# Last layer norms moved into the attention steps by tiles, and the second routing split 8 and 8, in a two-layer attention and expert kernel

## The edit

The statistics, moments and scalings of the last layer norm are made tile by tile inside the attention steps (`tile_stats`, `tile_moments`, `tile_apply`); groups 0 and 1 are normed by step 31. The last tile's transposed heads and its projection go to columns 128 to 383 of bank 7 rather than to bank 5. TensorE leaves its loop at step NS + 2, and the last values, outputs, transposes and router products follow in a written-out order; the four groups are turned into banks 4, 6, 0 and 1. The calls of `keep_busy` at steps 33 to 36 go, and four multiplications stand between the last groups. The second routing is cut into tiles 0 to 7 and 8 to 15, the first batch placed ahead of the last group's logits. The copy of the last group out of PSUM follows the first batch's exponentials.

```diff
--- before.py
+++ after.py
@@ -37,7 +37,7 @@
 SKIP = 2 * TOP * TOK
 NX = 8
 EW = ET + 1
-KEEP_AT = {2: 1, 3: 1, 5: 1, 6: 1, 33: 1, 34: 1, 35: 1, 36: 1}
+KEEP_AT = {2: 1, 3: 1, 5: 1, 6: 1}
 NW = 4
 ROUND = 1.5 * 2.0 ** 23
 LN_EPS = 1e-5
@@ -360,13 +360,15 @@
 
 
         spec_b, kv_b, q_b, att_b = bank[0:2], bank[2:4], bank[4], bank[5:7]
-        turn_b = {(r, g): bank[g % 2] if r == 2 else bank[7] for r in range(PT) for g in range(NG)}
+        turn_b = {(r, g): bank[7] for r in range(2) for g in range(NG)}
+        turn_b[2, 0], turn_b[2, 1], turn_b[2, 2], turn_b[2, 3] = bank[4], bank[6], bank[0], bank[1]
         turn_b[0, 1], turn_b[1, 3] = bank[6], bank[5]
         up_b, spread_b, acc_b, logit_b = bank[0:2], bank[2:4], bank[4:6], [bank[7], bank[3]]
         last_logit_b = bank[2]
         side_b = bank[6]
         s_b, prbT_b, o_b, ot_b, y_b = [bank[4], bank[6]], bank[0:2], bank[2:4], bank[7], bank[5]
         NS = 2 * NT
+        y_at = [y_b[:, 0:2 * P]] * (NT - 1) + [ot_b[:, P:3 * P]]
         QUERY, KEY = 0, 1
         rank_b, rows_b = bank[6], bank[4]
         ext_b, eup_b, ey_b = bank[0:2], bank[2:4], bank[6:8]
@@ -720,7 +722,7 @@
                 act.wait_ge(oT_ready, t + 1)
                 if t >= 2:
                     act.wait_ge(y_ready, t - 1)
-                copy(oT[:, t % 2], y_b[:, 0:P]).then_inc(oT_copied, 1)
+                copy(oT[:, t % 2], y_at[t][:, 0:P]).then_inc(oT_copied, 1)
 
             for n in range(NS + 6):
                 if n < NS:
@@ -737,13 +739,16 @@
                     copy_turned(1, 3)
                 if n == 4:
                     copy_whole(NG + 3, y_b)
+                if n == NS + 2:
+                    copy_turned(2, 0)
                 if n >= 7 and n % 2 == 1:
                     copy_oT((n - 7) // 2)
 
-            for g in range(NG):
-                copy_turned(2, g)
-            exp_logits(2, 0, NT - GT)
-            exp_logits(3, NT - GT, NT)
+            copy_turned(2, 1)
+            copy_turned(2, 2)
+            exp_logits(2, 0, NT // 2)
+            copy_turned(2, 3)
+            exp_logits(3, NT // 2, NT)
             nc.scalar.activation(table_s[:, 1:2], table_s[:, 0:1], ACT.Gelu)
 
             def copy_exT(i):
@@ -1015,11 +1020,31 @@
                 dve.wait_ge(y_ready, t + 1)
                 if t % GT == 0:
                     dve.wait_ge(crow_added, t // GT + 1)
-                nc.vector.tensor_tensor(X[:, t, :], X[:, t, :], y_b[:, P:P + D], ALU.add).then_inc(y_added, 1)
-
-            early_norms = {
-                NS: (norm_stats, 0), NS + 2: (norm_stats, 1), NS + 4: (norm_apply, 0), NS + 5: (norm_apply, 1),
-                NS + 6: (norm_stats, 2), NS + 7: (norm_stats, 3)}
+                nc.vector.tensor_tensor(X[:, t, :], X[:, t, :], y_at[t][:, P:P + D], ALU.add).then_inc(y_added, 1)
+
+            def tile_stats(t):
+                n = normed_by(3, t // GT) - 1
+                dve.wait_ge(y_added, t + 1)
+                dve.wait_ge(xn_ready, n - 1)
+                step(nc.vector.bn_stats(stats[:, n % 2, t % GT, :], X[:, t, :]))
+
+            def tile_moments(t):
+                n = normed_by(3, t // GT) - 1
+                settle()
+                last = nc.vector.bn_aggr(mv[:, n % 2, t % GT, :], stats[:, n % 2, t % GT, :])
+                if t % GT == GT - 1:
+                    last.then_inc(stats_ready, 1)
+
+            def tile_apply(t):
+                n = normed_by(3, t // GT) - 1
+                dve.wait_ge(stats_ready, n + 1)
+                dve.wait_ge(rstd_ready, n + 1)
+                last = nc.vector.tensor_scalar(xn3[:, t // GT, t % GT, :], X[:, t, :], mv[:, n % 2, t % GT, 0:1],
+                                               rstd[:, n % 2, t % GT:t % GT + 1], ALU.subtract, ALU.mult)
+                if t % GT == GT - 1:
+                    last.then_inc(xn_ready, 1)
+
+            apply_at = {20: 0, 22: 1, 24: 2, 26: 3, 28: 4, 29: 5, 30: 6, 31: 7}
 
             def attend(n):
                 m = n - 4
@@ -1050,11 +1075,12 @@
                                             orec[:, m % 2].unsqueeze(3).to_broadcast([P, HB, 2, DK]), ALU.mult).then_inc(o_ready, 1)
                 if n >= 9 and n % 2 == 1:
                     add_heads((n - 9) // 2)
-                if n in early_norms:
-                    work, g = early_norms[n]
-                    if work is norm_stats:
-                        dve.wait_ge(y_added, min(NT, (g + 1) * GT))
-                    work(3, g)
+                if n in apply_at:
+                    tile_apply(apply_at[n])
+                if n >= 11 and n % 2 == 1:
+                    tile_stats((n - 11) // 2)
+                if n >= 12 and n % 2 == 0:
+                    tile_moments((n - 12) // 2)
 
             scale_hidden(UNITS - 2)
             attend(0)
@@ -1068,15 +1094,21 @@
             norm_stats(2, NG - 1)
             attend(2)
             norm_apply(2, NG - 1)
-            for n in range(3, NS + 8):
+            for n in range(3, NS + 4):
                 attend(n)
-
-
-            for g in range(2, NG):
-                norm_apply(3, g)
-            for k, lo, hi in ((2, 0, NT - GT), (3, NT - GT, NT)):
-                logit_differences(k, 1, lo, hi)
-                route(k, 0.0, lo, hi)
+            norm_apply(3, 2)
+            add_heads(NT - 2)
+            tile_stats(NT - 3)
+            add_heads(NT - 1)
+            tile_stats(NT - 2)
+            tile_stats(NT - 1)
+            for t in range(NT - GT, NT):
+                tile_moments(t)
+            logit_differences(2, 1, 0, NT // 2)
+            norm_apply(3, 3)
+            route(2, 0.0, 0, NT // 2)
+            logit_differences(3, 1, NT // 2, NT)
+            route(3, 0.0, NT // 2, NT)
 
 
             def row(v, n):
@@ -1290,8 +1322,8 @@
                     pe.wait_ge(att_added, 2)
                 if (r, g) == (1, 3):
                     pe.wait_ge(group_added, NG)
-                if r == 2 and g >= 2:
-                    pe.wait_ge(xT_ready, n - 1)
+                if (r, g) == (2, 0):
+                    pe.wait_ge(sdif_ready, NS)
                 for t in range(GT):
                     last = nc.tensor.transpose(turn_b[r, g][:, t * P:(t + 1) * P], xn_at(r + 1, g)[:, t, :], id_s[:, :])
                 last.then_inc(turned, 1)
@@ -1300,8 +1332,8 @@
                 pe.wait_ge(ld[f"gate{f}"], 16)
                 pe.wait_ge(xT_ready, r * NG + g + 1 if f else (g // HG + 1) * HG)
                 for j in range(g * GT, (g + 1) * GT):
-                    last = mm((last_logit_b if (f, g) == (1, 3) else logit_b[f])[:, j * NE:(j + 1) * NE], xT[:, j * P:(j + 1) * P], gate_s[f][:, :])
-                if g == NG - 1 or g == (NG - 2 if f else HG - 1):
+                    last = mm((last_logit_b if f and g >= HG else logit_b[f])[:, j * NE:(j + 1) * NE], xT[:, j * P:(j + 1) * P], gate_s[f][:, :])
+                if g in (HG - 1, NG - 1):
                     last.then_inc(logits_ready[f], 1)
 
             transform(0)
@@ -1463,17 +1495,17 @@
 
             def turn_values(t):
                 pe.wait_ge(o_ready, 2 * t + 2)
-                if t >= 1:
+                if 1 <= t < NT - 1:
                     pe.wait_ge(y_added, t)
-                nc.tensor.transpose(y_b[:, 0:P], osb[:, t % 2].rearrange("p f j h d -> p (f j h d)"),
+                nc.tensor.transpose(y_at[t][:, 0:P], osb[:, t % 2].rearrange("p f j h d -> p (f j h d)"),
                                     id_s[:, :]).then_inc(oT_ready, 1)
 
             def outputs(t):
                 pe.wait_ge(oT_copied, t + 1)
-                mm(y_b[:, P:P + D], oT[:, t % 2], wo_s[:, :]).then_inc(y_ready, 1)
+                mm(y_at[t][:, P:P + D], oT[:, t % 2], wo_s[:, :]).then_inc(y_ready, 1)
 
             pe.wait_ge(hid_ready, UNITS)
-            for n in range(NS + 6):
+            for n in range(NS + 2):
                 if n in KEEP_AT:
                     if n >= 2:
                         pe.wait_ge(prbT_copied, min(NS, n - 1))
@@ -1501,12 +1533,20 @@
                     outputs((n - 7) // 2)
 
             turn_group(2, 0)
+            turn_values(NT - 2)
+            turn_values(NT - 1)
+            outputs(NT - 2)
             turn_group(2, 1)
+            outputs(NT - 1)
+            keep_busy(prbT_b[1][:, :], 1)
             logits(1, 2, 0)
             logits(1, 2, 1)
-            for g in range(2, NG):
-                turn_group(2, g)
-                logits(1, 2, g)
+            turn_group(2, 2)
+            keep_busy(prbT_b[1][:, :], 1)
+            logits(1, 2, 2)
+            keep_busy(prbT_b[1][:, :], 2)
+            turn_group(2, 3)
+            logits(1, 2, 3)
 
 
             pe.wait_ge(sel_ready, 1)
```

## The computation

```python
# third stage: heads of 8 columns
scores = jnp.einsum('bhqd,bhkd->bhqk', Q, K) * DK ** (-0.5)
scores = jnp.where(mask == 0, -jnp.inf, scores)
attn = jax.nn.softmax(scores, axis=-1)
out = jnp.einsum('bhqk,bhkd->bhqd', attn, V)
out = out.transpose(0, 2, 1, 3).reshape(q.shape[0], q.shape[1], D)
x = x + out @ Wo.T + bo
# fourth stage: layer norm, then two of eight experts for each token
xf = layernorm(x).reshape(-1, C)
logits = jnp.einsum('nc,ec->ne', xf, router_w)
probs = jax.nn.softmax(logits, axis=-1)
top_w, top_i = jax.lax.top_k(probs, TOP_K)
top_w = top_w / jnp.sum(top_w, axis=-1, keepdims=True)
comb = jnp.einsum('nk,nke->ne', top_w, jax.nn.one_hot(top_i, E, dtype=xf.dtype))
h = jax.nn.gelu(jnp.einsum('nc,ech->enh', xf, w1), approximate=False)
y = jnp.einsum('enh,ehc->enc', h, w2)
x = x + jnp.einsum('ne,enc->nc', comb, y)
```

## Baseline

| what | us |
|---|---|
| median of 3 runs | 408.29 (407.81 to 408.53) |
| the profiled execution, its own time | 407.57 |
| span of the profiled execution | 405.8 |
| busy: PE / PEld / DVE / ACT / POOL | 331.4 / 241.0 / 232.1 / 176.3 / 137.6 |
| mean granted TensorE clock | 0.938 of full |

### Profiler output for the unedited kernel

One profiled execution on the slowest core, in us unless ns is written; L12 is line 12 of the kernel. 1 busy time (PEld: TensorE's weight loads), 2 busy tenths in 40 slices (PEclk: granted clock), 3 DMA queues, 4 the chain that ended last, 5 costly groups with the idle time before them and its releaser, 6 DMA issues.

```text
span 405.8 us, 8114 instructions
## 1 busy us (share of the span) xinstructions
PE 331.4 (82%) x2737; PEld 241.0 (59%) x2737; DVE 232.1 (57%) x704; ACT 176.3 (43%) x350; POOL 137.6 (34%) x170
## 2 busy tenths in 40 slices
PE   1998989889999999999999998711798887888710
PEld 1656557457666676664566665611498877777710
DVE  2737699497744624377677778589433333323206
ACT  8345423532484364445777773210044333333205
POOL 4111020120644521411200002202477777777730
PEclk9999999999999999999999999655699999999965
DMA  7910000000121332567333200200011111111236
GB/s 216 374 27 2 0 0 2 1 2 0 40 78 33 102 102 77 165 203 219 92 93 91 71 2 27 78 1 0 22 53 53 49 50 50 47 51 43 53 76 240
DMA packets 27177, 29.25 MB, mean 72 GB/s; under 512 B 4961, under 2 KB 21543, under 8 KB 26754
## 3 DMA queue, kind: packets, MB, share of 16 engines
q1 hardware_dynamic: 24642, 24.08, 19.3%
q0 software_dynamic: 2496, 4.66, 4.3%
HBM read 21.38 MB, written 7.80 MB: 72 GB/s over the span
## 4 chain that ended last, share of the span: by engine, by line
PE 26%; DVE 10%; issue 9%; POOL 8%; DMA 5%; ACT 1%; POOLq 0%; SPq 0%; DVEq 0%; ACTq 0%
PE bank L1187 18%; POOL arena L582 6%; PE bank L1444 5%; POOL expert_out L596 2%; DMA expert_out<-arena,to_i 2%; PE bank L1462 2%; DMA arena<-normed,from_i 2%; DVE shared L1137 1%; DMA shared<-expert_out 1%; PE bank L1296 1%; DVE X L1176 1%; DVE X L1181 1%; DVE shared L1134 1%; DVE stats L788 1%; DVE CT L805 0%
## 5 line engine op out<-in xcount | busy, mean ns | idle before, releaser
L602 ACT ACTIVATE arena<-bank 128x128 f32<-128x128 f32 (+1 forms) x71 | 23.1, 352 | 86.5 <-PE bank L1531 58.3
L545 POOL TENSOR_SCALAR veps<-mv 128x4 f32<-128x4 f32 x16 | 4.0, 252 | 151.2 <-DVE mv L791 151.0
L582 POOL DMA_INDIRECT arena<-normed,from_i x39 | 38.6, 989 | 19.6 <-issue 11.0
L596 POOL DMA_INDIRECT expert_out<-arena,to_i x39 | 39.3, 1008 | 11.9 <-issue 10.4
L1187 PE MATMUL bank<-arena 128*128 128x128 f32 x312 | 41.5, 276 | 0.0
L1187 PE MATMUL bank<-w_s,arena 128*128 x312 | 41.2, 275 | 0.0
L1187 PE MATMUL bank<-W,spec 128*128 128x128 f32 (+1 forms) x128 | 38.3, 443 | 1.8 <-ACT arena L602 1.8
L1171 DVE COPY arena<-bank 128x128 f32<-128x128 f32 x39 | 11.4, 291 | 48.4 <-DMA expert_out<-arena,to_i 35.3
L1187 PEld LDWEIGHTS bank<-w_s,arena 128*128 128x128 f32 x312 | 38.0, 192 | 0.1
L1187 PEld LDWEIGHTS bank<-arena 128*128 128x128 f32 x312 | 37.8, 191 | 0.0
L1187 PE MATMUL bank<-xT,up_s 128*128 128x512 f32 x72 | 37.7, 605 | 0.0
(11 more groups left out here) (204 smaller groups left out, 639.8 us busy)
## 6 DMA issues: line engine op xcount, KB each, us to landing
w_s<-in_w SPq DMA_DIRECT2D x2, 1024.0 KB, 5.4
shared<-expert_out SPq DMA_DIRECT2D x8, 256.0 KB, 5.1
stack<-w_s SPq DMA_DIRECT2D x8, 192.0 KB, 2.7
shared<-stack SPq DMA_DIRECT2D x16, 96.0 KB
stack<-arena SPq DMA_DIRECT2D x8, 192.0 KB, 4.6
arena<-stack SPq DMA_DIRECT2D x16, 96.0 KB
w_s<-in_w SPq DMA_DIRECT2D x2, 768.0 KB, 8.4
X<-in_x_t SPq DMA_DIRECT2D x4, 256.0 KB, 6.9
```

What stands on the lines that cost most here:

```text
L582: nc.gpsimd.indirect_dma_start(ex[:, i % NX], None, normed[:, :], bass.IndirectOffsetOnAxis(ap=from_i[:, i:i + 1], axis=0)).then_inc(ex_lo ...
L596: nc.gpsimd.indirect_dma_start(expert_out[:, :], bass.IndirectOffsetOnAxis(ap=to_i[:, i:i + 1], axis=0), ey[:, i % 4], None, bounds_check= ...
L602: return nc.scalar.activation(dst, src, ACT.Copy)
```

## On the chip

Change in run time: -1.4%.

The kernel after takes 402.46 us (median of 4 runs, 402.19 to 402.80) against 408.05 us of the kernel before (4 runs beside it): a ratio of 0.9861, 95% interval 0.9846 to 0.9876, or 5.6 us less. Its profiled execution took 402.59 us with a span of 400.8 us; the mean granted clock is 0.953.

The account below looks back on a forecast made before the run. TensorE was taken to fill the attention steps, with the gain in the chain behind them: selection at 263.5 against 270.11, 6.6 us less, minus 0.6 for slips and gaps, giving 402.3 us, range 400.3 to 405.5.

Parts of the forecast that it names:

- The attention steps would lengthen by 0.3 us at most: Attention steps: tile norms, about 0.5 us a step in steps 20 to 31, about fill idle time; 0.3 us longer at most.
- The last moments at 252.6 and the first logits at 254.0: Behind the steps: last moments 2.9 us earlier, at 252.6; logits of groups 0 and 1 (1.97 us) there by 254.0.
- The first batch of eight tiles in 3.5 us: Second routing: first batch estimated at 3.5 us, between the 12-tile and 4-tile batches, while TensorE turns and multiplies the last groups.
- The last logits off the path, and a selection at 263.5: Behind the steps: 1.85 us of half-clock products leave the path; second batch adds about 4.3 us; selection at 263.5, against 270.11.
- A gain of 6.6 us, less 0.6 for what I did not see: Whole kernel: earlier selection saves 6.6 us, placement and experts unchanged; 0.6 taken off for slipping steps and unseen gaps.
- The clock as the doubt: were it to fall at 254, only 2 us would be gained: Behind the steps: clock falling as early as 254 puts last logits near 263.6; only 2 us gained (406).
- The strongest way to a slower kernel, steps grown by 0.4 us each: Attention steps: queued norm work delays differences and divisions in 21 steps; 8.4 us lost against 6.6, about 410; slower given 0.04.

## Looking back

### Why the prediction was right, and which of its steps missed

The main cause of the 5.6 us is that two parts of the change work only together: the last layer norm made by tiles inside the attention steps, and TensorE's new order behind them. The early norms alone gave 0.7 us (407.36 against 408.05; 1.6 us by the profile), and the new order, banks and routing without the early norms gave nothing that can be measured (407.31 against 408.18). Even the upper ends of the two 95% intervals, 1.6 and 1.7 us, add up to only 3.3. With both the kernel takes 402.46. In the kernel before, the chain of waits behind the steps went through VectorE's group statistics, whose last moments closed 79.8 us after the first maxima of the attention steps (76.5 in the kernel after), through the scalings, and through turnings and products at half clock. With the early norms alone VectorE is free and waits (1.15 us for an output and 2.63 us for the logits, both of TensorE, and 1.54 us for GpSimd's reciprocal roots), while TensorE's outputs still come one after the other through one bank. With the order alone TensorE waits 2.22 us for the first normed group, and the granted clock is 0.57 in that stretch.

The second of these parts is itself several changes. Measured one by one are the last tile's own part of PSUM, the split of the routing and the four new multiplications (below). What is left, TensorE's written-out order and the removal of the four old `keep_busy` multiplications from steps 33 to 36, was only changed together. With the early norms alone those old multiplications, 1.02 us each, still stood between the last outputs, so how much of the gain is the order's and how much theirs is open.

Step by step:

- *The attention steps would lengthen by 0.3 us at most.* Nearly right. From the first to the last maxima it is 66.7 us before and 67.1 after, 0.4 more, although VectorE went from 7.83 to 9.18 us busy in the ten from 230 to 240. That is about 0.3 us a step there, less than the 0.5 forecast. Its added work went into the idle time before the turned heads; TensorE stayed at ten of ten. The Trainium skill's page "Perfetto Trace Analysis", under "Optimization Strategy", says that stretches with different limits can be interleaved. The trace agrees: the norms cost about 0.4 us inside the steps, where TensorE sets the pace, and came off a stretch that VectorE set.
- *The last moments at 252.6 and the first logits at 254.0.* Measured 252.66 and 254.1, of which 0.4 us is the later start of this profile; counted from the first maxima the moments came 3.3 us earlier than before, against 2.9 forecast. The 1.97 us taken for the first products at full clock was a little off: in the kernel before the clock was already falling at their end, and at full clock they take 1.85.
- *The first batch of eight tiles in 3.5 us.* Measured 3.51 (255.53 to 259.04); the second batch with its differences and exponential took 4.36 us against 4.3 forecast.
- *The last logits off the path, and a selection at 263.5.* This is the step that missed. The last products no longer ran at half clock (1.03 us rather than 1.85), but they stayed on the path: I had the last logits ready before the first batch ended at 259.04, and they came at 260.4, while VectorE stood 1.49 us. The term left out of the sum is the pair of multiplications between the third group's products and the fourth group's turning, 1.96 us on TensorE while the normed group had been ready since 255.6. Without the pair the wait is gone, the selection comes 87.3 us after the first maxima (88.7 with the pair, 87.7 by the forecast), and the kernel takes 401.29 us.
- *A gain of 6.6 us, less 0.6 for what I did not see.* The selection came 5.6 us earlier. So the forecast of 402.3 was met by 402.46 partly by luck: a lump taken off for unseen gaps stood near what the pair cost, 1.2 us, and the kernel before took 408.05 us in this comparison rather than the 408.29 that the forecast started from. The lump was not a reading of the profile; the pair stood in the diff and could have been priced from the multiplications of the same kind.
- *The clock as the doubt: were it to fall at 254, only 2 us would be gained.* It held until 260. Whether a fall with all of the change in place costs the 4 us that I put on it was not measured. What was measured is that the four new `keep_busy` multiplications as a whole gain nothing: with all of them out, the clock fell as early as 252.5 to 253, the last products ended at 260.58 rather than 260.43, and the time was 402.58 us. In that form an early fall left all of the 5.6 us.
- *The strongest way to a slower kernel, steps grown by 0.4 us each.* Did not happen: some 0.4 us in all.

Of the other parts, the last tile's own part of PSUM, with the order that it allows, is worth 1.2 us (with the shared bank 403.68 us). The routing of 8 and 8 is worth nothing here: with 12 and 4 tiles the time was 402.58 us, because the batch of eight only turned its shorter time into the wait. Whether 8 and 8 pays once the pair is gone was not measured. The fastest kernel of all was the one without the pair, 401.29 us; it keeps the first two of the four multiplications.

### What to carry to other kernels

When VectorE has idle time in each step of a stretch that TensorE sets, work of the next stage can be fed into it by tiles, but here the gain came only when the engine behind it also got an order and banks that let it use the earlier data. Price both sides, for either half alone may give little, as here. A multiplication made to hold the clock that delays a turning whose data is ready is a term of the sum like any other.

### What the runs showed of the hardware

Without the four multiplications the granted clock fell from 1.00 to 0.50 within 250 to 255 us, although TensorE was busy 4.07 us of five in the window ahead (4.02 in the kernel with all four) and its longest idle time there was 0.53 us. With `keep_busy` multiplications of 1.02 us each time ahead of the first logits' products and of the third group's, it stayed at 1.00 to 260, with the pair and without it. The Trainium skill's page "TensorE: Matmul & The Clock Gate", under "A second HAM failure mode: psum-queue depth-cycling", tells of a kernel whose clock goes back and forth because TensorE idles briefly and often between groups of multiplications; this run has such short gaps, but it shows one fall in the stretch and no going back and forth.

A routing batch of three times the tiles takes only half as long again (4.21 against 2.84 us): 3.51 us from sum to shares for 8 tiles in the kernel after, against 4.21 for 12 (262.29 to 266.50) and 2.84 for 4 (267.24 to 270.08) in the kernel before. So two batches of 8 take as long as 12 and 4 do (2 x 3.51 against 7.05 us), and only their places in time differ.
